# Another order of work at both ends of the query stage of a four-layer kernel

### Which function is being tuned?

```python
# end of layer two: residual of the quantized feed-forward layer
x = x + tanh(g_ffn[0]) * ffn0(layernorm(x))
# layer three: hidden_q = layernorm(x), kv_c = ctx (4, 512, 128)
q_hk  = (hidden_q @ Wq.T).reshape(B, S, 16, 128)
q_big = einsum('bshk,hkq->bshq', q_hk, w_kc_q)       # 384 wide
q_big = rope(q_big)
q_r   = einsum('bshq,hqr->bhsr', q_big, W_qr)        # 64 wide
k_r   = einsum('bld,hdr->bhlr', rope(kv_c), W_kr)
attn  = softmax(einsum('bhsr,bhlr->bhsl', q_r, k_r))
ctx_c = einsum('bhsl,bld->bhsd', attn, rope(kv_c))
ctx_lat = einsum('bhsd,hkd->bhsk', ctx_c, w_kc_kv)
x = x + tanh(g_xattn[1]) * (ctx_lat as (B, S, 2048)) @ Wo.T
# layer four: quantized feed-forward, its ternary weights prepared beside layer two
```

### What was edited?

The last four tiles' row factors move from VectorE to GpSimd. ScalarE's and VectorE's lists at the first passage get another order: the copies out of PSUM banks stand ahead of the preparation of weights, and the last three weight pieces no longer come after the eleventh split. At the second passage the third products 29 to 31 no longer wait for the saved low parts, the third head's weights and the third item's queries are fetched ahead of the last query stores, softmax rows 0 to 5 are scaled by ScalarE instead of GpSimd, and the work of attention step 1 is interleaved anew on TensorE, ScalarE and VectorE.

```diff
@@ residual
     row_stats(e, w, dc, K.NX, K.X, t, S_["nxs"])
-    if t == 15:
-        w.wait_ge(S_["nxs"], NT)
-        row_factors_vector(e, w, dc, K.NX, slice(12, 16))
@@ feed0_gpsimd
-        if step % 4 == 3 and 0 <= t < 15 and t % 4 == 3:
+        if step % 4 == 3 and 0 <= t < NT and t % 4 == 3:
             g = t // 4
             w.wait_ge(S_["nxs"], 4 * g + 4)
             row_factors_gpsimd(e, w, pc, K.NX, g, S_["nxf"])
@@ asks_sync
+        if step == 68:
+            fetch_weights(e, w, K, A, 2)
+            fetch_queries(e, w, K, A, 2)
@@ ask_third
-    w.wait_ge(S_["ql"], p)
+    w.wait_ge(S_["ql"], p if p < 29 else 0)
@@ asks_scalar
+        if step == 66:
+            scaled_scalar(e, w, K, A, 0)
+            scaled_scalar(e, w, K, A, 1)
@@ ask_norm
-    w.wait_ge(S_["nxf"], min(t // 4 + 1, 3))
+    w.wait_ge(S_["nxf"], t // 4 + 1)
@@ asks_gpsimd
-        if n == 63:
-            scaled(e, w, K, A, 0)
@@ scaled
+SCALED_BY_SCALAR = 6
+def scaled_scalar(e, w, K, A, x):
+    w.wait_ge(K.S["rec"], x + 1)
+    w.wait_ge(K.S["exp"], x + 1)
+    e.activation(A.e[:, x % EB, :], A.e[:, x % EB, :], ACT.Copy, scale=A.ri[:, x % 8:x % 8 + 1]).then_inc(K.S["pl"].sem, 1)
 def scaled(e, w, K, A, x):
+    if x == SCALED_BY_SCALAR:
+        w.wait_ge(K.S["pl"], x)
@@ attend_sync
-        if h is not None and h + 2 < NH:
+        if h is not None and 0 < h and h + 2 < NH:
             fetch_weights(e, w, K, A, h + 2)
-        if step + 2 < 64:
+        if 0 < step and step + 2 < 64:
             fetch_queries(e, w, K, A, step + 2)
@@ attend_tensor
-            turn(4 * n + 1)
+            if n != 1:
+                turn(4 * n + 1)
         h = folded(step)
         if h:
...
             fold_tensor(e, w, K, A, h, PS[7])
+        if n == 1:
+            turn(5)
@@ attend_scalar
             high(4 * n)
+            if step == 1:
+                scaled_scalar(e, w, K, A, 2)
+                scaled_scalar(e, w, K, A, 3)
             high(4 * n + 1)
...
-        if n < 64:
+        if step == 1:
+            power(e, w, K, A, 4)
+            power(e, w, K, A, 5)
+            high(2)
+            scaled_scalar(e, w, K, A, 4)
+            high(3)
+            power(e, w, K, A, 6)
+            scaled_scalar(e, w, K, A, 5)
+        elif n < 64:
             for x in range(2 if n == 0 else 0, 3):
                 power(e, w, K, A, 4 * n + x)
         n = step - 1
-        if 0 <= n < 64:
+        if 0 < n < 64:
             high(4 * n + 2)
             high(4 * n + 3)
@@ attend_vector
-            most(e, w, K, A, 4 * n + 3)
+            if n != 1:
+                most(e, w, K, A, 4 * n + 3)
...
                 share(e, w, K, A, 4 * n + 1)
+            if n == 1:
+                low(2)
+                most(e, w, K, A, 7)
+                low(3)
             share(e, w, K, A, 4 * n + 2)
-        if 0 <= m < 64:
+        if 0 < m < 64:
             low(4 * m + 2)
             low(4 * m + 3)
@@ attend_gpsimd
-    for x in range(1, 256):
+    for x in range(SCALED_BY_SCALAR, 256):
         scaled(e, w, K, A, x)
@@ run_scalar
     feed0_turned(e, w, K, F, 63)
+    feed0_up(e, w, K, F, 62)
+    feed0_columns(e, w, K, F, 13, 0)
     ask_weights_scalar(e, w, K, Q, 0, 0)
     norms(4)
+    feed0_up(e, w, K, F, 63)
+    splits(1)
     feed0_weights(e, w, K, F, 18)
-    feed0_columns(e, w, K, F, 13, 0)
-    splits(1)
+    feed0_columns(e, w, K, F, 13, 1)
     shift(e, w, K, F, 14, 0)
     splits(2)
-    feed0_up(e, w, K, F, 62)
+    shift(e, w, K, F, 14, 1)
     norms(5)
-    shift(e, w, K, F, 14, 1)
-    feed0_up(e, w, K, F, 63)
-    feed0_columns(e, w, K, F, 13, 1)
...
     shift(e, w, K, F, 15, 1)
+    feed0_weights(e, w, K, F, 22)
     splits(9)
     feed0_columns(e, w, K, F, 15, 0)
+    feed0_weights(e, w, K, F, 23)
     feed0_columns(e, w, K, F, 15, 1)
     splits(10)
     ask_high(e, w, K, Q, 1)
+    feed0_weights(e, w, K, F, 24)
     splits(11)
-    feed0_weights(e, w, K, F, 22)
-    feed0_weights(e, w, K, F, 23)
-    feed0_weights(e, w, K, F, 24)
     ask_high(e, w, K, Q, 2)
@@ run_vector
     whole(e, w, K, F, 13, 0)
+    whole(e, w, K, F, 13, 1)
     add_up(e, w, K, F, 14, 2)
     add_up(e, w, K, F, 14, 3)
     hidden_scale(e, w, dc, K, F, 14)
     residual(e, w, dc, K, F, 12)
-    whole(e, w, K, F, 13, 1)
```

More of the change, by code:

```diff
@@ L160 @@
 TAKEN["nxb"] = ("wtot", 1)
-TAKEN["rms"] = ("nxf", 3)
+TAKEN["rms"] = ("nxf", 4)
 TAKEN["k2"] = ("krot", 4)
```

### What did one profiled run look like?

How to read it: one execution, slowest core, us unless ns; L and a number is a source line. 1 busy time by engine, 2 the same in 40 slices (tenths; PEclk the granted TensorE clock), 3 DMA queues, 4 the chain that set the end, 5 groups by cost and what they waited for, 6 DMA issues and landing times.

```text
span 1747.8 us, 27857 instructions
## 1 busy us (share of the span) xinstructions
PE 1670.6 (96%) x9694; PEld 1172.0 (67%) x9744; DVE 1504.4 (86%) x2940; ACT 1002.7 (57%) x1816; POOL 808.1 (46%) x856
## 2 busy tenths in 40 slices
PE   8798899999978999999999999999999999999999
PEld 5577766666656666676665577787787778874443
DVE  6988889999998899999999877777777778878885
ACT  7888678858986222111111666566566666646664
POOL 3100022121221678666666776676676676666110
PEclk9999999999998999999999999999999999999999
DMA  9764116435762232323333522322323222233434
GB/s 326 263 205 164 37 62 162 107 73 118 169 157 97 65 110 75 91 67 86 80 79 106 157 85 76 95 65 81 97 65 81 82 66 76 53 106 88 93 88 106
DMA packets 157915, 186.05 MB, mean 106 GB/s; under 512 B 85584, under 2 KB 112464, under 8 KB 154576
## 3 DMA queue, kind: packets, MB, share of 16 engines
q1 hardware_dynamic: 146016, 153.00, 31.9%
q10 hardware_dynamic: 11760, 31.27, 6.1%
HBM read 110.83 MB, written 37.75 MB: 85 GB/s over the span
## 4 chain that ended last, share of the span: by engine, by line
PE 59%; DVE 7%; POOL 1%; issue 1%; ACT 1%; DMA 1%; SPq 0%; ACTq 0%; DVEq 0%
PE ps L2509 6%; PE ps L2498 5%; PE ps L2065 4%; PE ps L2567 4%; PE ps L2614 3%; PE ps L2616 3%; PE ps L2615 3%; PE ps L2569 3%; PE ps L2568 3%; PE ps L1629 3%; PE ps L1647 3%; PE ps L2020 3%; PE ps L1621 3%; PE ps L2022 2%; PE ps L2021 2%; PE ps L2043 2%
## 5 line engine op out<-in xcount | busy, mean ns | idle before, releaser
L2537 POOL TENSOR_SCALAR E<-E,ri 128x512 f32<-128x512 f32 x256 | 396.7, 1570 | 187.6 <-DVE ri L2532 187.6
L2307 POOL TENSOR_TENSOR R<-R,R 128x512 f32<-128x512 f32 x128 | 162.4, 1292 | 146.1 <-DVE R L2248 146.0
L2518 ACT ACTIVATE E<-ps,nm 128x512 f32<-128x512 f32 x256 | 175.3, 691 | 79.7 <-DVE nm L2525 79.7
L2632 ACT ACTIVATE TH<-ps 128x512 fp32r<-128x512 f32 x256 | 140.1, 601 | 135.0 <-PE ps L2509 135.0
L2683 DVE TENSOR_TENSOR TL<-ps,TH 128x512 fp32r<-128x512 f32 x256 | 165.2, 685 | 27.1 <-ACT TH L2632 25.7
L2127 ACT ACTIVATE KH<-ps 128x512 fp32r<-128x512 f32 x64 | 38.3, 598 | 243.3 <-PE ps L2045 233.7
L2525 DVE TENSOR_REDUCE nm<-ps 128x1 f32<-128x512 f32 x256 | 162.3, 678 | 8.7 <-PE ps L2498 8.7
L1563 POOL TENSOR_SCALAR sc<-sc,gs 128x1 f32<-128x1 f32 x32 | 15.0, 469 | 310.3 <-DVE sc L1432 310.3
L2509 PE MATMUL ps<-CST,E 128*128 128x128 f32 x1024 | 134.1, 273 | 3.2 <-POOL E L2537 1.7
L2509 PEld LDWEIGHTS ps<-CST,E 128*128 128x128 f32 x1024 | 118.9, 140 | 24.2 <-POOL E L2537 4.7
L1423 DVE SCALAR_TENSOR_TENSOR U<-fTH,sc,ps 128x512 f32<-128x512 f32 x128 | 94.9, 744 | 26.7 <-PE ps L1629 18.2
(11 more groups left out here) (274 smaller groups left out, 4522.8 us busy)
## 6 DMA issues: line engine op xcount, KB each, us to landing
wr<-in_wff SPq DMA_DIRECT2D x24, 1024.0 KB, 5.4
aw<-in_wff ACTq DMA_DIRECT2D x40, 512.0 KB, 4.5
scratch<-QS SPq DMA_DIRECT2D x128, 128.0 KB, 2.4
KS<-KP SPq DMA_DIRECT2D x64, 256.0 KB, 3.6
QR<-scratch SPq DMA_DIRECT2D x64, 256.0 KB, 3.5
keys<-KST SPq DMA_DIRECT2D x32, 256.0 KB, 3.3
KR<-keys SPq DMA_DIRECT2D x30, 256.0 KB, 3.8
wscr<-awb ACTq DMA_DIRECT2D x24, 256.0 KB, 3.0
```

The costliest lines, as they stand in the source:

```text
L2307: e.tensor_tensor(Q.r1[:, z, c, :], Q.r1[:, z, c, :], ask_r2(Q, n)[:, c, :], ALU.add).then_inc(S_["radd"].sem, 1)
L2518: e.activation(A.e[:, x % EB, :], K.PS[x % 4][:], ACT.Exp, bias=A.nm[:, c], accum_out=A.sm[:, c]).then_inc(S_["exp"].sem, 1)
L2537: e.tensor_scalar(A.e[:, x % EB, :], A.e[:, x % EB, :], A.ri[:, x % 8:x % 8 + 1], None, ALU.mult).then_inc(K.S["pl"].sem, 1)
```

### What were the times without the change?

| what | us |
|---|---|
| median of three runs | 1746.77 (1746.47 to 1748.21) |
| profiled execution, its own time | 1749.59 |
| its span in the trace | 1747.8 |
| PE (TensorE matmul) busy | 1670.6 (96%) |
| DVE (VectorE) busy | 1504.4 (86%) |
| ACT (ScalarE) busy | 1002.7 (57%) |
| POOL (GpSimd) busy | 808.1 (46%) |

### What happened to the run time?

New time over old: 0.9985, so close to no change.

The changed kernel takes 1744.82 us (median of 21 runs, 1744.09 to 1746.34) against 1747.35 us for the kernel before in the same comparison (21 runs; one of 2314.69 us, far above all the others, is left out of the ratio; the others lie between 1744.78 and 1751.23). The ratio is 0.9985 with a 95% interval of 0.9979 to 0.9991: 2.5 us or 0.15% faster, where 4.8 us were forecast. The profiled execution's own time is 1746.24 us, near the upper end of these runs, and its span 1744.4 us.

The account below looks back on a forecast made before the run. No engine was held saturated at either passage: TensorE waits for a chain over VectorE, ScalarE and GpSimd, and is full afterwards, so gains last. 1746.8 - 1.5 (first passage) - 3.3 (second) = 1742.0 us, range 1737.5 to 1746.2.

Parts of the forecast that it names:

- the likeliest case: Whole kernel: faster by over 0.2%, given a chance of 0.60.
- the case that it held less likely: Whole kernel: time within 0.2% of the kernel before, given a chance of 0.33.
- four terms: First passage 1.5 us; in the second, third products 0.96 us, early weight fetch 1.3 us, softmax rows on ScalarE 1 us.
- The early fetch: Second passage: fetching weights early takes away the fold's wait of 1.3 us.
- The freed third products: Second passage: without TensorE's 3.0 us wait, rotations and GpSimd's last addition (ends 967.27) still gate the last projection: 0.96 us gained.
- Six softmax rows scaled by ScalarE: Second passage: a row should take about 0.7 us less on ScalarE than on GpSimd; 1 us put on that.
- the forecast's own reason for a slower kernel: Both passages: ScalarE becomes the limit, through five weight passes and six scalings; then about 1750 us, slower having chance 0.07.
- The first passage: Rotation at best 3.94 us sooner, less 2.46 us delay of ScalarE's last column copy: 1.5 us gained, lasting to the end.

### Why the forecast had the direction and missed the size

The forecast was 1742.0 us, 4.8 us faster, with a gain of over 0.2% as the likeliest case. Measured were 1744.82 us against 1747.35: 2.5 us or 0.15%, inside its range of 1737.5 to 1746.2 and in the case that it held less likely. That the total lies in the range is luck in part: of the four terms behind it two gave nothing that can be measured, one held only in some executions, and one was larger than forecast.

The main cause of the 2.5 us is the second passage, and in it the fetch of a head's weights ahead of the last query stores. Taking that fetch back out of the changed kernel left 1748.42 us, a ratio of 1.0001 (0.9992 to 1.001) to the kernel before: no gain at all. The changes of the second passage without any of the first gave a ratio of 0.9985 (0.9975 to 0.9995), that of the whole change. The fetch alone in the kernel before gave 0.9995 (0.9984 to 1.0006), which the time cannot tell from no gain, so the change needs the fetch, and the times do not show that the fetch is all of it.

- **The early fetch, forecast at 1.3 us: the right place, but too small.** The 1.3 us were the wait of the fold, the first product of a new head, for its weights. What lay on the chain was longer: VectorE's last split released the last stores on SyncE's queue (973.59 to 977.08), the queue issued the weights behind them, and these took 2.77 us to arrive. Added alone to the kernel before, the early fetch shortens the stretch from the last third product (the last projection of the query stage) to the maxima of attention step 2 by 1.57 us, from 14.48 to 12.91; over all traces of the old order it is 1.2 to 2.0 us. Taken out of the changed kernel alone it costs 2.78 us there, because in the new order a row's transposes and their copies stand between the fold and the maxima.
- **The freed third products, forecast at 0.96 us: right where the clock stayed full.** The forecast said that dropping the wait for the saved low parts lets the last third product go as far forward as GpSimd's last addition allows. In two kernels with this part, the one with the second passage alone and the changed kernel with the last row factors back on VectorE, it came 0.92 and 0.93 us earlier and waited for that addition. In the profiled execution of the changed kernel it came 0.28 us earlier: TensorE ran one third product early, then stood idle for 2.5 us until a rotation was done, the granted clock was 0.77 from 960 to 965, and the fold took 2.00 us instead of 1.13. What failed here is a term that the sum did not have: the lowered clock on the work behind the new idle time. The old order had paid for it too: behind its wait of 3.04 us a third product took 4.46 us instead of 2.79, with the clock at 0.74. Those 1.67 us are more than the whole 0.96, so at full clock the old order might have had nothing to gain here; no trace shows it at full clock. The Trainium skill, "TensorE: Matmul & The Clock Gate", section "What's actually happening", gives two levels of this clock, 1.2 and 2.4 GHz; a granted 0.77 over a window is then a mix of the two, and the fold's 2.00 us against 1.13 agree with it.
- **Six softmax rows scaled by ScalarE, forecast at 1.0 us: wrong.** The step that failed is the one from a row's shorter time on ScalarE to a shorter chain, which the forecast priced at 1 us without working it out. A row does take less there (0.73 us for 1.57), but ScalarE already had the exponentials and the high copies of the same step, and after the change two scalings (0.73 + 0.61 us) are in the chain that ends at the maxima. With the six rows back on GpSimd the stretch from the last third product to these maxima is 12.50 us instead of 12.68, and the kernel takes 1744.74 us, a ratio of 0.9976 (0.9965 to 0.9988), whose interval overlaps that of the changed kernel. So the forecast's own reason for a slower kernel, ScalarE becoming the limit, did come true in the second passage, at about 0.2 us.
- **The first passage, forecast at 1.5 us: near at the first rotation, not measurable at the end.** The forecast took 3.94 us between the last residual and the first rotation as saved and subtracted 2.46 us for ScalarE's weight passes ahead of its last column copy. The residual-to-rotation stretch went from 5.67 to 1.72 us, 3.95 saved; the copy came only 1.55 us later, since the four passes take 4.35 us from start to start, and idle time ahead of it (2.34 us) and ahead of an earlier copy, with a slightly earlier start, took up the rest. So the rotation came 2.40 us earlier. What failed is the step from the first rotation to the end. The row factors that left VectorE push GpSimd's additions onto two VectorE operations, which then take 1.03 and 2.24 us instead of 0.56 and 1.23: 1.48 us given back. With the factors back on VectorE in the changed kernel they take 0.56 and 1.25 us again, and the second rotation comes only 0.81 us later.
- **And the trace that the 1.5 us were read from was one of a low clock.** From the residual of tile 11 to the fourth rotation the old order took 78.58 us in the trace before, with granted clocks of 0.74 (540 to 545) and 0.66 (565 to 570), but 76.52 to 76.56 us in three executions at 1.00 in both. The new order took 76.86 to 76.90 us in five, with clocks of 0.66 to 0.76 from 540 to 545. That is 1.7 us less than the one and 0.3 us more than the other. Done alone, the new first passage gave 1747.01 us, a ratio of 0.9995 (0.9986 to 1.0005): no gain that can be measured, though this interval alone would still hold the 1.5 us. It may narrow the spread: the changed kernel's runs lie within 2.25 us and those of the other kernels with the new first passage within 2.5 to 4.1, while those without it spread over 5.7 us and more.

Put together, 1.5 + 0.96 + 1.3 + 1.0 = 4.8 us were forecast. In the pair of profiled traces the spans differ by 3.4 us: 1.72 in the first passage, mostly the low clock of the trace before, and 2.08 in the second, less 0.51 of the query stage between them. The second passage's 2.1 (2.7 where the clock stayed full) agrees with the 2.5 of the medians.

Open: how what the second passage gains beside the early fetch divides between the freed third products and the new order of attention step 1, as neither was run alone; whether the new order of ScalarE's list in the first passage itself brings the lowered clock from 540 to 545, which all six traces with it show and only one of four without it; and why the query stage between the passages takes 360.9 to 362.2 us in executions of the same code.

### What carries over to other kernels?

Follow a wait for a transfer back past its landing to the queue that issued it: here a 1.3 us wait stood for a chain through 3.5 us of stores ahead of the fetch in the same queue, and without the new order of that queue the change gained nothing. A faster engine for a piece of work shortens the path only if that engine has room at that moment; compare the queues, not the durations. Before a gain of a thousandth is read from one trace, look at the granted clock in that stretch, and look at a second execution of the same kernel.

### What did the runs show of the hardware that was not expected?

- An addition on GpSimd and some VectorE operations on SBUF data hold each other up. The split of WK with both inputs in SBUF took 1.03 us beside GpSimd's additions in the changed kernel and 0.56 in the kernel before, the two norms, which read one tensor in SBUF, 2.24 and 1.23 us. VectorE's split of K, which reads PSUM and SBUF, took 0.69 us either way. In the kernel before, where the split of WK started first, it kept its 0.56 us and GpSimd's addition took 1.64 us instead of 1.27. The Trainium skill, "SBUF — State Buffer", section "Who interferes with whom", says that VectorE's second pair of ports is also GpSimd's, that an operation with two SBUF inputs needs it and a tensor_scalar, such as the norms are, can take it, and that whichever started first blocks the other; these rows agree.
- The same instructions of the same kernel get different TensorE clocks in different executions: 0.74 and 1.00 from 540 to 545 in two executions of the kernel before, with VectorE, ScalarE and GpSimd busy alike in that window (4.92 and 4.93, 5.00 and 5.00, 0.28 and 0.28 us). The spans differ by 2.4 us, nearly the size of the gain under study.
